# Attention order's edge positions computed at the head of the mixing stage in place of between the sorting columns of the first stage

**Trace summary.** How to read it: one execution, slowest core, us unless ns; L and a number is a source line. 1 busy time by engine, 2 the same in 40 slices (tenths; PEclk the granted TensorE clock), 3 DMA queues, 4 the chain that set the end, 5 groups by cost and what they waited for, 6 DMA issues and landing times. The chain is left out here.

```text
span 1788.0 us, 24885 instructions
## 1 busy us (share of the span) xinstructions
PE 1530.1 (86%) x6797; PEld 912.3 (51%) x6847; DVE 1170.9 (65%) x2950; ACT 571.4 (32%) x1641; POOL 721.1 (40%) x879
## 2 busy tenths in 40 slices
PE   1699899999928999999956858999889998679997
PEld 1354577455524444444425635666656665345554
DVE  8699899598541111111116848989998888288995
ACT  5976310011111000000001116666666666211110
POOL 4000244211023566666204257777777775000000
PEclk9999999999958999999987968999999999699999
DMA  8000000421037666665122122221222242300001
GB/s 329 1 1 1 1 1 1 163 65 37 25 139 279 217 217 218 220 219 190 29 78 91 50 59 54 60 60 56 53 56 59 59 52 31 121 0 20 28 24 45
DMA packets 61186, 152.40 MB, mean 85 GB/s; under 512 B 15737, under 2 KB 26992, under 8 KB 60982
## 3 DMA queue, kind: packets, MB, share of 16 engines
q0 software_dynamic: 22960, 58.07, 12.3%
q1 hardware_dynamic: 23718, 71.25, 11.0%
q10 hardware_dynamic: 14432, 22.16, 3.7%
HBM read 116.83 MB, written 34.43 MB: 85 GB/s over the span
## 5 line engine op out<-in xcount | busy, mean ns | idle before, releaser
L1107 PE MATMUL hidden_ps<-ixing_and_expert_weights,token_turned 128*128 x544 | 237.7, 596 | 0.3 <-issue 0.2
L1430 POOL DMA_INDIRECT left_of_edge<-left_rows,gather_index x200 | 192.5, 962 | 87.4 <-issue 48.3
L1066 POOL DMA_INDIRECT edge_rows<-edge_row,source_i x160 | 189.0, 1181 | 48.8 <-issue 48.8
L1533 ACT ACTIVATE edge_value<-left_of_edge,edge_value 128x64 f32<-128x64 f32 x800 | 195.8, 336 | 0.1
L1181 DVE TENSOR_TENSOR expert_hidden<-hidden_ps,expert_bias 128x512 f32<-128x512 f32 x17 | 11.8, 692 | 258.8 <-PE hidden_ps L1107 258.8
L1107 PEld LDWEIGHTS hidden_ps<-ixing_and_expert_weights,token_turned 128*128 128x128 f32 x544 | 102.7, 191 | 123.5 <-issue 123.5
L905 PE MATMUL node_product<-mix,ixing_and_expert_weights 128*128 128x512 f32 x320 | 138.9, 593 | 1.9 <-PEq L99 1.9
L1465 DVE TENSOR_REDUCE slot_best<-score_spread_ps 128x4 f32<-128x512 f32 x200 | 136.8, 685 | 5.6 <-PE score_spread_ps L1590 5.5
L615 PE MATMUL chunk_fields<-high_one_hot,low_one_hot 125*128 125x440 f32 x320 | 123.6, 547 | 2.0 <-DVE high_one_hot L696 1.5
L1605 PE MATMUL message_ps<-left_of_edge,ident 128*128 128x256 f32 x400 | 125.1, 396 | 0.0
L1127 PE MATMUL result_ps<-expert_weight,hidden_turned 128*128 x272 | 119.6, 593 | 1.5 <-DVE hidden_turned L1194 1.5
(11 more groups left out here) (348 smaller groups left out, 2728.3 us busy)
## 6 DMA issues: line engine op xcount, KB each, us to landing
ixing_and_expert_weights<-in_L_ffn_w SPq DMA_DIRECT2D x8, 4096.0 KB, 16.9
expert_weight<-in_L_ffn_w POOLq DMA_DIRECT2D x8, 2048.0 KB, 8.9
token_rows<-zeros SPq DMA_DIRECT2D x17, 512.0 KB, 7.8
slot_token<-token_rows ACTq DMA_DIRECT2D x17, 512.0 KB, 3.8
expert_rows<-expert_result ACTq DMA_DIRECT2D x17, 512.0 KB, 2.7
x_nodes<-in_x SPq DMA_DIRECT2D x9, 512.0 KB, 8.9
out<-x_nodes SPq DMA_DIRECT2D x9, 512.0 KB
expert_bias<-in_L_ffn_b SPq DMA_DIRECT2D x8, 512.0 KB, 18.3
```

What stands on the lines that cost most here:

```text
L1066: pool.indirect_dma_start(out=edge_rows, in_=c.edge_row[:, j, :], in_offset=None, out_offset=bass.IndirectOffsetOnAxis(ap=c.edge_address[: ...
L1107: ins = pe.matmul(hidden_ps[:, j, cols], token_turned[:, j, k, :], weight1[:, buffer, k, cols], start=(k == 0), stop=(k == KT - 1))
L1430: pool.indirect_dma_start(out=left[:, j, k, :], out_offset=None, in_=left_rows, in_offset=bass.IndirectOffsetOnAxis(ap=index[:, j, k:k + 1 ...
L1533: ins = nc.scalar.mul(value[:, j % B2, k, h, 0:HW], left[:, j, k, h * HW:(h + 1) * HW], value[:, j % B2, k, h, HW:HW1])
```

**Old kernel.**

- time, median of 3 runs: 1787.59 us (1787.43 to 1790.03)
- the profiled execution's own time: 1789.77 us
- its span in the profile: 1788.0 us
- TensorE matmul busy: 1530.1 us (86%)
- VectorE busy: 1170.9 us (65%)
- ScalarE busy: 571.4 us (32%)
- GpSimd busy: 721.1 us (40%)

**Computes.**

```python
edge_index = jnp.stack([src, dst])
x = x + _L0_gnn_ref(_layernorm(x), edge_weight, L0_gnn_bias, edge_index)      # W[dst, src] += weight; x @ W.T + bias
x = x + _L0_ffn_ref(_layernorm(x)[None], router_w, router_b, w1, b1, w2, b2)[0]  # top-1 of 8 experts, gated
x = x + _L1_gnn_ref(_layernorm(x), edge_index, rms_w, W_down, Wl, Wr, att, W_up) # softmax over the edges of each dst
x = x + _L1_ffn_ref(_layernorm(x)[None], w_gate, w_up, w_down)[0]                # fp4-quantised weights and inputs
```

**Patch.** The attention order leaves the first stage. What depends on the edge's tile is stored there in the third field of `edge_row`; the compare, the ten scans, the starts and the places are done by VectorE at the head of the mixing stage, and the two total matmuls by TensorE after the first half of the first node tile. The group owners are computed at the stage's end, after the token places. As the working memory is that of expert 0's weights, their load moves from ahead of the weight tiles to ahead of the third, behind a semaphore. The functions `scan_classes`, `start_classes`, `place_members`, `own_units` and `count_totals` are unchanged.

```diff
--- before.py
+++ after.py
@@ -429,7 +429,7 @@
     EARLY, BEFORE, ALONE = 2, 8, 12
     shared_column = [j >= ALONE and j % 3 != 0 for j in range(EJ)]
     shared_until = [sum(shared_column[:j]) for j in range(EJ + 1)]
-    ROWS_AT, SCANS_AT, TOTALS_AT, PLACES_AT, OWNERS_AT = 24, 44, 50, 64, 84
+    ROWS_AT, OWNERS_AT = 24, 44
     with ExitStack() as ctx:
         sb, ps, sem = pools(nc, ctx)
 
@@ -474,9 +474,8 @@
         high_hot = sb("high_one_hot", [EP, RING, 2, NCHUNK])
         empty_edges = sb("empty_edges", [P, NS, 4])
         zeros = sb("zeros", [P, D])
-        row, address = c.edge_row, c.edge_address
-        edge_so_far = spare[:, 0:NT * EJ].rearrange("p (b j) -> p b j", b=NT)
-        edge_member = spare[0:EP, CLASSES * EJ:(CLASSES + NT) * EJ].rearrange("p (b j) -> p b j", b=NT)
+        row = c.edge_row
+        all_one = sb("class_all_one", [P, CLASSES])
 
         total = sb("node_sum", [P, NT])
         away = sb("node_minus_mean", [P, NT])
@@ -490,12 +489,10 @@
         totals_ps = ps("class_totals", [P, HALF])
         chunk_ps = ps("chunk_fields", [P, HALF])
         turned_ps = ps("mixing_turned_ps", [P, 2, KT // 2, P])
-        owner_ps = totals_ps[0:1, 2 * (CLASSES + NT):2 * (CLASSES + NT) + NPAIR]
-        k = sorting_memory(sb, ps, sem, c, "edge", EP, NT, EJ, NG, so_far=edge_so_far, totals=totals_ps[:, 2 * CLASSES:2 * (CLASSES + NT)])
+        owner_ps = totals_ps[0:1, 2 * CLASSES:2 * CLASSES + NPAIR]
 
         patterns = sem("class_patterns_ready")
         step = sem("sorting_step")
-        other_step = sem("attention_order_step")
         counted = sem("classes_counted")
         class_totals = sem("class_totals_ready")
         owners_counted = sem("pair_owners_counted")
@@ -606,8 +603,6 @@
                 if j == RING:
                     pe.wait_ge(owners_counted, 1)
                     pe.matmul(owner_ps, pair_owner[0:NPAIR, :], c.ident[0:NPAIR, 0:NPAIR], start=True, stop=True).then_inc(owners_ready, 1)
-                if j == TOTALS_AT:
-                    count_totals(nc, pe, c, k, EP, NT)
                 if shared_column[j]:
                     pe.wait_ge(scaled, shared_until[j + 1])
                 else:
@@ -620,9 +615,8 @@
         @block.vector
         def _(dve):
             link = Link(dve, step)
-            other = Link(dve, other_step)
             v = nc.vector
-            v.memset(k.all_one[:], 1.0)
+            v.memset(all_one[:], 1.0)
             v.memset(owner_row[:], float(CLASSES - 1))
             link(v.memset(continued, 1.0))
             link(v.memset(continued[:, :, 0:1], 0.0))
@@ -664,7 +658,7 @@
             link(v.tensor_copy(units_i[:], units_f[:]))
             link(v.tensor_scalar(units_i[:], units_i[:], 8, None, ALU.arith_shift_right))
             link(v.tensor_copy(units_f[:], units_i[:]))
-            link(v.tensor_tensor_scan(units_end[:], k.all_one[:, 0:CLASSES], units_f[:], 0.0, ALU.mult, ALU.add))
+            link(v.tensor_tensor_scan(units_end[:], all_one[:], units_f[:], 0.0, ALU.mult, ALU.add))
             link(v.tensor_tensor(start[:], units_end[:], units_f[:], ALU.subtract))
             link(v.tensor_scalar(start[:], start[:], float(PAIR * P), -1.0, ALU.mult, ALU.add))
             link(v.tensor_tensor(start[:], start[:], totals_ps[:, 0:CLASSES], ALU.add))
@@ -703,21 +697,10 @@
             v.tensor_copy(c.tile_end[:], units_end[0:1, :].rearrange("p (t q) -> p t q", q=QUARTERS)[:, :, QUARTERS - 1])
             columns(RING, ROWS_AT)
             link(v.memset(row[:], 0.0))
-            link(v.tensor_copy(row[:, :, 0], raw.src[:]))
+            v.tensor_copy(row[:, :, 0], raw.src[:])
+            v.tensor_copy(row[:, :, 2], bucket[:])
             link(v.scalar_tensor_tensor(row[:, :, 1], bucket[:], -float(P), dst_f[:], ALU.mult, ALU.add))
-            link(v.tensor_tensor(edge_member, spread(bucket[:], 1, NT), spread(c.unit_number[0:EP, 0:NT], 2, EJ), ALU.is_equal))
-            columns(ROWS_AT, SCANS_AT)
-            scan_classes(nc, dve, k, EP, edge_member, EJ)
-            columns(SCANS_AT, PLACES_AT)
-            start_classes(nc, dve, other, k, EP, edge_member, EJ, 9)
-            columns(PLACES_AT, OWNERS_AT)
-            place_members(nc, dve, other, k, EP, edge_member, EJ)
-            other(v.tensor_scalar(bucket_i[:], k.position[:], P - 1, None, ALU.bitwise_and))
-            other(v.tensor_scalar(k.position[:], k.position[:], 7, None, ALU.arith_shift_right))
-            other(v.scalar_tensor_tensor(address, bucket_i[:], float(NS), k.position[:], ALU.mult, ALU.add))
-            columns(OWNERS_AT, OWNERS_AT + 10)
-            own_units(nc, dve, other, k, NT, NG, c.group_tile[:])
-            columns(OWNERS_AT + 10, OWNERS_AT + 20)
+            columns(ROWS_AT, OWNERS_AT)
 
             dve.wait_ge(owners_ready, 1)
             link(v.tensor_copy(owner_row[:, 0:NPAIR], owner_ps))
@@ -726,7 +709,7 @@
             for n in reversed(range(PACK - 1)):
                 link(v.scalar_tensor_tensor(packed[:], packed[:], float(CLASSES), by_pack[:, :, n], ALU.mult, ALU.add))
             link(v.tensor_copy(c.pair_pack[:], packed[:]))
-            columns(OWNERS_AT + 20, EJ)
+            columns(OWNERS_AT, EJ)
 
             dve.wait_ge(moved, EJ)
             v.tensor_copy(c.chunk_weight, chunk_ps[:, NCHUNK:2 * NCHUNK])
@@ -754,7 +737,7 @@
 
 
 def mix_and_route(nc, c, mix, mixing, bias, router_w, router_b, token_rows, w1, b1, weight1, bias1, first_loaded,
-                  q_gate, q_up, q_down, in_rows, down_rows):
+                  q_gate, q_up, q_down, in_rows, down_rows, spare):
 
 
     STEPS = 5
@@ -781,6 +764,10 @@
         small_ps = ps("logit_and_totals", [P, HALF])
         logit_ps = small_ps[:, 0:XE]
         k = sorting_memory(sb, ps, sem, c, "token", P, XE, NT, XS, totals=small_ps[:, XE:3 * XE])
+        edge_so_far = spare[:, 0:NT * EJ].rearrange("p (b j) -> p b j", b=NT)
+        edge_member = spare[0:EP, NT * EJ:2 * NT * EJ].rearrange("p (b j) -> p b j", b=NT)
+        ke = sorting_memory(sb, ps, sem, c, "edge", EP, NT, EJ, NG, so_far=edge_so_far, totals=small_ps[:, 3 * XE:3 * XE + 2 * NT])
+        inside_i = sb("edge_inside_i", [EP, EJ], I32)
         raw_wide = sb("raw_weight", [P, 2, D])
         raw_thin = raw_wide[:, :, 0:FF]
         wide = Quantiser("weight_quantiser", nc, sb, sem, D)
@@ -797,6 +784,8 @@
         mixed = sem("nodes_mixed")
         summed = sem("node_summed")
         loaded = sem("router_loaded")
+        edge_step = sem("edge_order_step")
+        edges_placed = sem("edges_placed")
         chosen = sem("choice_step")
         step = sem("token_step")
         placed = sem("tokens_placed")
@@ -809,9 +798,11 @@
             sp.dma_start(weight[:], router_w.rearrange("(k p) e -> p k e", p=P)).then_inc(loaded, 16)
             sp.dma_start(router_bias[:], router_b.partition_broadcast(P)).then_inc(loaded, 16)
 
-            load_expert(sp, 0, weight1, w1, bias1, b1, first_loaded)
             for n, (w, b, rows) in enumerate(wide_tiles):
                 after(sp, turned, 2 * (n - 1))
+                if n == 2:
+                    sp.wait_ge(edges_placed, 1)
+                    load_expert(sp, 0, weight1, w1, bias1, b1, first_loaded)
                 sp.dma_start(raw_wide[0:rows, n % 2, :], (q_gate, q_up)[w][b * P:b * P + rows, :]).then_inc(wide_here[n % 2], 16)
             for n in range(THIN):
                 sp.wait_ge(turned, 2 * (WIDE - 1 + n) if n < 2 else 2 * WIDE + n - 1)
@@ -904,6 +895,8 @@
                     for b in range(KT):
                         ins = pe.matmul(mixed_ps[:, t % 2, cols], mixing[:, t, b, :], mix[:, b, cols],
                                         start=(b == 0), stop=(b == KT - 1))
+                    if t == 0 and half == 0:
+                        count_totals(nc, pe, c, ke, EP, NT)
                 ins.then_inc(mixed, 1)
 
             def score(t):
@@ -932,7 +925,16 @@
         @block.vector
         def _(dve):
             link = Link(dve, step)
-            link(nc.vector.memset(k.all_one[:], 1.0))
+            nc.vector.memset(k.all_one[:], 1.0)
+            edge = Link(dve, edge_step)
+            nc.vector.memset(ke.all_one[:], 1.0)
+            edge(nc.vector.tensor_tensor(edge_member, spread(c.edge_row[:, :, 2], 1, NT), spread(c.unit_number[0:EP, 0:NT], 2, EJ), ALU.is_equal))
+            scan_classes(nc, dve, ke, EP, edge_member, EJ)
+            start_classes(nc, dve, edge, ke, EP, edge_member, EJ, 9)
+            place_members(nc, dve, edge, ke, EP, edge_member, EJ)
+            edge(nc.vector.tensor_scalar(inside_i[:], ke.position[:], P - 1, None, ALU.bitwise_and))
+            edge(nc.vector.tensor_scalar(ke.position[:], ke.position[:], 7, None, ALU.arith_shift_right))
+            nc.vector.scalar_tensor_tensor(c.edge_address, inside_i[:], float(NS), ke.position[:], ALU.mult, ALU.add).then_inc(edges_placed, 1)
 
             link(nc.vector.tensor_scalar(order[:], c.iota[:, 0:XE], -1.0, float(XE), ALU.mult, ALU.add))
```

(3 more changed lines are left out.)

**Forecast.** The prediction took TensorE to set the pace in the first stage's column loop. From 1787.6 us it took 4.3 off and added 0.8 for the mixing stage, about 1784; it predicted 1783.8 us, range 1780.5 to 1787.8.

**Effect.** Change in run time: +0.27%.

The changed kernel takes 1793.49 us (median of 22 runs) and the kernel before 1788.53 us in runs beside it: a ratio of 1.0027, 95% interval 1.0021 to 1.0033, so about 5 us slower. The forecast was 4 us faster.

What follows compares the result with a forecast made beforehand.

Steps and rivals of the forecast that it cites:

- a hole in TensorE's work: First stage's column loop, 130 to 150 us: 11 passes lost, 3.9 us; about 4.3 us gained with two total matmuls gone.
- the charge of 0.8 us for the mixing stage: Head of the mixing stage: 0.8 us for the total matmuls and such and a short TensorE wait for the totals.
- the margin for TensorE: Mixing stage's first two tiles: TensorE wants totals after 6.9 us, compare and scans take about 6.2, so it hardly waits.
- The rival: Mixing stage: GpSimd's three bias additions delay VectorE's scans and small copies, TensorE stands still 5 us or more, 1791 us; slower 0.07.
- the gap: Mixing stage: VectorE waited 19.14 us for the first weight tile, until 333.27 us; about 16 us of moved work fits there.

**Why the prediction was wrong.**

**The main cause.** The change is slower because VectorE's ten running counts, moved to the head of the mixing stage, meet GpSimd's three bias additions there. Three of the counts take about 2.6 us each in place of 0.46, TensorE stands still for 6.55 us waiting for their totals, and then runs its next 48 passes in 23.76 us in place of 20.8, at a granted clock of 0.54 on average from 320 to 330 us, which is mostly the lower level (1.2 GHz). With the three additions left out (the rows of three node tiles then miss the bias), the counts took 3.94 us in place of 10.25, the wait was 0.24 us, the passes took 20.85 us, and the kernel took 1785.55 us in place of 1793.49. With the additions only put behind the edge addresses, the counts again took 3.94 us and the kernel 1786.84 us. The kernel before took 1788.98 us beside these two runs, so even without the collision the change gains some 2 to 3 us (the smaller figure not clear of nothing), and not the 4 forecast.

**The balance.** Counted from the mixing stage's first matmul, the first weight tile is turned after 38.1 us in place of 28.4, 9.7 us more: 6.55 of standing still, 0.9 for the total matmuls, 3.0 for the low clock, less a wait of 0.74 us for that tile which the kernel before had. Against it stands 4.9 us from the first stage, which leaves 4.8 us; the medians differ by 5.0.

**The gain in the first stage was right.** The prediction read a hole in TensorE's work where VectorE left the one-hot columns, and sized it at 4.3 us. The hole is gone (57 passes from 130 to 150 us in place of 45), and the mixing stage starts 4.9 us earlier in this profile. In the four profiles of the experiments, whose first stage is the same but for the target of one copy, it starts 3.1 to 5.1 us earlier.

**The step that failed** was the charge of 0.8 us for the mixing stage. It said that compare and scans would take about 6.2 us and so be done before TensorE had its first half tile, after 6.9 us. It took the scans' 3.93 us from a stretch in which GpSimd was idle (0.00 us busy there) and put them beside three GpSimd additions of 6.96 us, as if a duration belonged to an instruction and not also to what runs beside it. The stretch of the kernel before from which the 3.93 us came (engines in the order PE, PEld, DVE, ACT, POOL, then clock and DMA):

```profile
100.00:110.00 10.00, 9.85 (x28) 4.85 (x27) 9.97 (x37) 5.68 (x15) 0.00 (x0) 1.00 0.00 0
```

Measured, compare and scans took 13.2 us. With the additions left out and the compare as it was written, they took 6.9 us, so the margin for TensorE was nil even then, and the wait 0.24 us. In place of the 0.8 us charged, the head of the mixing stage cost 9.7 us more than before. (The forecast's sum, 1784.1 us, and its last line, 1783.8, differ by 0.3 us; nothing hangs on that.)

**The rival was the right one and was priced too low.** The prediction named just this case, additions holding up the scans and a wait of 5 us or more at 1791 us, but gave slower only 7 chances in 100. The trace of the kernel before had the sign. This is the view of one line, VectorE's normalising step in the mixing stage (durations min, median and max in ns, then first and last start), and below it one such step beside an addition and one without:

```profile
L375 DVE TENSOR_SCALAR ixing_and_expert_weights<-x_nodes,routing_moments,outing_inverse_deviation x10: 814/2826/2835, 345.8 to 491.4; 128x1024 f32<-128x1024 f32 x10
...
345.74 2.34 POOL L828 TENSOR_TENSOR x_nodes<-x_nodes,bias_rows 128x1024 f32<-128x1024 f32 x1
345.81 2.82 DVE L375 TENSOR_SCALAR ixing_and_expert_weights<-x_nodes,routing_moments,outing_inverse_deviation 128x1024 f32<-128x1024 f32 x1 [0.68 <-POOL outing_inverse_deviation L398]
...
474.76 0.81 DVE L375 TENSOR_SCALAR ixing_and_expert_weights<-x_nodes,routing_moments,outing_inverse_deviation 128x1024 f32<-128x1024 f32 x1 [0.66 <-POOL outing_inverse_deviation L398]
```

Seven of the ten start just behind one of the seven later additions and take 2.82 or 2.83 us; the last three, beside which no addition ran, took 0.81 us. So one addition of 2.3 us held up each of the long ones by 2.0. At that price three additions in the gap are worth some 6 us of VectorE (an estimate from these rows), and the margin before TensorE waits was only 0.7 us. The Trainium skill states a rule for the scans in "SBUF — State Buffer", section "Who interferes with whom": a VectorE instruction with two SBUF inputs contends with a GpSimd instruction that reads SBUF, and whichever of them starts second is blocked until the first ends. The trace agrees: a scan reads two tiles in SBUF, an addition reads `x` and the bias rows, and one scan per addition took about 2.6 us in place of 0.46. That sentence is about two inputs; the normalising step reads only one full tile from SBUF, and its 2.83 us show that it was held up as well.

**Two smaller misses.** The clock was left out: the prediction had a wait cost only its length, but after 6.55 us of standing still came a stretch granted 0.54, worth another 3.0 us, and after a wait of 4.82 us (with the totals taken half a tile later) the next 32 passes took 15.56 us in place of 13.90. And the compare, 1.83 us from a contiguous row, was priced as unchanged although it now reads every fourth element of the edge rows: 2.90 us, and 1.76 with a contiguous row put back. That alone would not have saved the change: with the row put back TensorE still waited 5.25 us.

**What was not the cause.** The expert's 4 MB load, moved behind two weight tiles, stood in its new place also in the two kernels with the additions left out or put later, which took 1785.55 and 1786.84 us; and in the changed kernel, from the first weight tile's turn (4.8 us late) to the token totals at the stage's end (4.7 us late), the offset does not grow. The loads that land during the scans do not slow them: with the additions left out the DMA share was 0.58, and the scans took 3.94 us. The group owners, moved to the stage's end, do not show: TensorE's next work behind the stage starts at 544.29 us in place of 539.74, 4.6 us late.

**What stays open.** How much of the 3.0 us at low clock the wait alone brought was not separated by a run. The granted clock fell behind waits of 6.55, 5.25 and 4.82 us (in the changed kernel, with the contiguous row, and with the totals taken half a tile later), and the passes behind took 3.0, 2.0 and 1.7 us longer; it stayed at 1.00 behind a wait of 2.36 us (with the additions put behind the edge addresses). Behind the mixing stage the profiles of the two kernels drift by a us or two (their spans differ by 3.7 us, the medians by 5.0), and no run here says why.

**What to carry to other kernels.**

An idle gap of one engine is only worth what its neighbour leaves of it: before work is moved into a gap, look at what the other engines do in that same gap, and read the trace for what an instruction takes beside them; here GpSimd's bias additions ran in it and made ten scans 6.3 us longer. Where a fast engine waits for a moved chain, compare the margin (0.7 us in the forecast) with the longest single instruction that can get in the way (2.4 us). And a wait of a few us on TensorE can be charged more than its length, by what the trace shows of the clock behind it.

**What the runs showed of the hardware.**

- Operations of VectorE with one input are held up by GpSimd's additions as well: a copy of 125x10 elements took 2.13 us in place of 0.17 (in the kernel with the contiguous row), and two `TENSOR_SCALAR` of 128x64 took 1.02 and 1.69 us in place of 0.20 and 0.19 (in the kernel with the additions behind the edge addresses), while there a reduction of 128x1024 beside the same additions kept its 1.22 us.
- A compare of 1,600 elements a partition took 2.90 us with an input at a distance of 16 bytes and 1.76 us with a contiguous one. The Trainium skill's "SBUF — State Buffer", section "Specifications (TRN2)", gives lines of 16 bytes that want two hits each for full bandwidth; these two times agree.
